# A mixture-of-experts kernel after attention: the first shared pair begun inside the last attention group, the last routing in seven pieces, and the shared pairs split four and four instead of six and two

## What was changed

- Six shared pairs first and two last become four and four (EARLY 6 to 4).
- The row scatters that stood in the last attention group from its step 5 on leave it: one follows each late projection on GpSimd, the rest follow behind those.
- The transposes of pair 0 stand ahead of the last weighted sums (`pv`) of attention, and its `up` ahead of the last group's transposes (`norm`). For this, the PSUM banks of the pipeline are laid in another order.
- The late routing has seven pieces in slots of their own: gate, route, hits, shares, rank, counts, tiles, with the list behind them.
- The first three late weight loads are issued after the last score matmul instead of after the last weighted sum. The low parts of the last three of the seven late weights are made by GpSimd instead of VectorE. The late splits stand in iterations -1 to 2 instead of 0 to 4.
- All sixteen pad writes are issued in one run, right behind the load of the third routed pair; before, two stood behind each load from the third on.
- The first eight scatters of the last block are interleaved with the first three choices of rows on GpSimd. A shared pair's update of `x1` waits for the scatters of its own block alone.

```diff
@@ -58,7 +58,7 @@
 NSHP = NT // 2
-EARLY = NSHP - TH // 2
+EARLY = NSHP // 2
 NFULL = ((GROUPS - 1) * HALF * TOPK - NE * (P - 1)) // P // 4 * 4
@@ -451,16 +451,26 @@
                       if 0 <= s - lag < TH])
-    steps += [[("gate", b, q)], [("route", b, q)], [("rank", b, q)], [("list", 1)]]
+    steps += [[("gate", b, q)], [("route", b, q)], [("hits", b, q)], [("shares", b, q)], [("rank", b, q)],
+              [("counts", 1)], [("tiles", 1)], [("list", 1)]]
     return steps
-SEQ = plan()
+def scatters_last(seq):
+    first = seq.index(("st", NK - 1, 5, 0))
+    late = [item for item in seq[first:] if item[0] == "scat"]
+    return [item for n, item in enumerate(seq) if n < first or item[0] != "scat"], late
+SEQ, SCAT_LATE = scatters_last(plan())
+LAST_PV, LAST_EVAC, LAST_NORM = [[i for i in SEQ if i[0] == kind][-1] for kind in ("pv", "evac", "norm")]
+LAST_ST = [i for i in SEQ if i[0] == "st"][-1]
 STEPS_LATE = rows_steps()
...
-SLOTS = dict(zip([(i, second) for i in range(-2, 3) for second in range(2)][:9] + [(3, 0), (4, 0)], STEPS_LATE))
+SLOTS = dict(zip([(i, second) for i in range(-2, 6) for second in range(2)], STEPS_LATE))
@@ -476,13 +486,21 @@
 PV_NO, EVAC_NO = count("pv"), count("evac")
+def last_pv(slot):
+    return max(n for n in PV_NO.values() if (n - 1) % NPROB == slot)
 PROJ_NO, CP_NO, LN_NO = count("proj"), count("cp"), count("ln")
...
 LASTCP, LASTGATE = ("cp", B - 1, TT - 1), ("gate", B - 1, NHALF - 1)
-LAST_AT = {0: LASTU[0:2], 1: LASTU[2:4], 3: LASTU[4:6], 4: LASTU[6:]}
+LAST_AT = {-1: LASTU[0:2], 0: LASTU[2:4], 1: LASTU[4:6], 2: LASTU[6:]}
+LOW_DVE = 4
 BASE, TOP = 16512, 229344
@@ -652,11 +670,11 @@
         psR = pb("psR", [P, HALF], F32, moe)
+        psR2 = pb("psR2", [P, HALF], F32, moe)
+        psY = pb("psY", [P, 2, HALF], F32, moe)
         psX = pb("psX", [P, 2, KC, P], F32, moe)
         psG = pb("psG", [P, 2, 2, P], F32, moe)
-        psR2 = pb("psR2", [P, HALF], F32, moe)
-        psY = pb("psY", [P, 2, HALF], F32, moe)
         moe.close()
...
@@ -894,9 +913,11 @@
+            sp.wait_ge(s_T, T_NO[LAST_ST])
+            for u in LASTU[0:3]:
+                load_weights(u)
             sp.wait_ge(s_pv, len(PV_NO))
-            for u in LASTU[0:4]:
-                load_weights(u)
+            load_weights(LASTU[3])
@@ -932,8 +953,9 @@
                     sp.dma_start(xs[:, n % NXS, t, :], xs_dram[bass.ds(rows[2 * (n % 2) + t], P), :]).then_inc(s_xs[n % NXS], 16)
-                if 0 <= n - NXS + 1 < NE // 2:
-                    pads(2 * (n - NXS + 1))
+                if n == NXS - 1:
+                    for e0 in range(0, NE, 2):
+                        pads(e0)
@@ -1057,8 +1079,17 @@
             nc.gpsimd.memset(w_[:, :, :], 0.0).then_inc(s_gzero, 1)
+            left = list(SCAT_LATE)
             for item in LATE:
                 run(item)
+                if item[0] == "cp" and left:
+                    run(left.pop(0))
+            for item in left:
+                run(item)
+            for n, u in list(enumerate(LASTU))[LOW_DVE:]:
+                hi, lo, raw = weight_part(u)
+                pool.wait_ge(s_whi2, n + 1)
+                nc.gpsimd.tensor_tensor(lo, raw, hi.bitcast(F32), ALU.subtract).then_inc(s_wlo2p, 1)
@@ -1083,9 +1114,9 @@
-            for n in range(NSCAT):
-                scatter_rows(B - 1, NHALF - 1, n)
             for n in range(AHEAD):
+                for k in range(n * NSCAT // AHEAD, (n + 1) * NSCAT // AHEAD):
+                    scatter_rows(B - 1, NHALF - 1, k)
                 choose(n)
@@ -1219,9 +1250,6 @@
-            for item in SEQ:
-                run(item)
             def split_rows(m):
@@ -1271,11 +1299,17 @@
+            for item in SEQ:
+                if item == LAST_EVAC:
+                    act.wait_ge(s_pv, last_pv(0))
+                    split_rows(0)
+                run(item)
             act.wait_ge(s_pv, len(PV_NO))
                     scaled(i - 2)
-                if i + 2 < NPAIR:
+                if 0 < i + 2 < NPAIR:
                     split_rows(i + 2)
@@ -1314,6 +1348,23 @@
             nc.vector.memset(nu[:, :], 0.0)
+            def route_hits(tiles):
+                idf = x1row[:, tiles, ID]
+                link(nc.vector.tensor_tensor(
+                    hit[:, :, :, :], iota_b[:, :].unsqueeze(1).unsqueeze(1).to_broadcast([P, TH, TOPK, NE]),
+                    idf.unsqueeze(3).to_broadcast([P, TH, TOPK, NE]), ALU.is_equal))
+                with nc.allow_low_precision("0 or 1 and their sums below 2, exact in bf16"):
+                    nc.vector.tensor_reduce(out=pick[:, :, :], in_=hit[:, :, :, :].rearrange("p i k e -> p i e k"),
+                                            op=ALU.add, axis=AX_X).then_inc(s_pick, 1)
+            def route_shares(tiles):
+                link(nc.vector.tensor_reduce(out=tsum[:, :, 0], in_=top[:, :, 0:TOPK], op=ALU.add, axis=AX_X))
+                link(nc.vector.reciprocal(trec[:, :, :], tsum[:, :, :]))
+                nc.vector.scalar_tensor_tensor(out=x1row[:, tiles, WT], in0=top[:, :, 0:TOPK], scalar=0.5,
+                                               in1=trec[:, :, :].to_broadcast([P, TH, TOPK]), op0=ALU.mult, op1=ALU.mult)
             def run(item):
@@ -1413,19 +1464,18 @@
                     link(last)
-                    idf = x1row[:, tiles, ID]
-                    link(nc.vector.tensor_copy(idf, idx[:, :, 0:TOPK]))
-                    link(nc.vector.tensor_tensor(
-                        hit[:, :, :, :], iota_b[:, :].unsqueeze(1).unsqueeze(1).to_broadcast([P, TH, TOPK, NE]),
-                        idf.unsqueeze(3).to_broadcast([P, TH, TOPK, NE]), ALU.is_equal))
-                    with nc.allow_low_precision("0 or 1 and their sums below 2, exact in bf16"):
-                        nc.vector.tensor_reduce(out=pick[:, :, :], in_=hit[:, :, :, :].rearrange("p i k e -> p i e k"),
-                                                op=ALU.add, axis=AX_X).then_inc(s_pick, 1)
-                    link(nc.vector.tensor_reduce(out=tsum[:, :, 0], in_=top[:, :, 0:TOPK], op=ALU.add, axis=AX_X))
-                    link(nc.vector.reciprocal(trec[:, :, :], tsum[:, :, :]))
-                    nc.vector.scalar_tensor_tensor(out=x1row[:, tiles, WT], in0=top[:, :, 0:TOPK], scalar=0.5,
-                                                   in1=trec[:, :, :].to_broadcast([P, TH, TOPK]), op0=ALU.mult, op1=ALU.mult)
+                    link(nc.vector.tensor_copy(x1row[:, tiles, ID], idx[:, :, 0:TOPK]))
+                    if item not in LATE:
+                        route_hits(tiles)
+                        route_shares(tiles)
+                elif kind in ("hits", "shares"):
+                    _, b, q = item
+                    t0 = tile_of(b, q * TH)
+                    (route_hits if kind == "hits" else route_shares)(slice(t0, t0 + TH))
+                elif kind == "counts":
+                    tile_counts(True)
+                elif kind == "tiles":
+                    tile_rows(True)
                 elif kind == "rank":
@@ -1438,8 +1488,10 @@
                     nc.vector.tensor_copy(slotu[:, h, :, :], slots[:, :, :]).then_inc(s_slot, 1)
-                    if item[1] == B - 1:
-                        tile_list(item)
+                    if item[1] == B - 1 and item not in LATE:
+                        dve.wait_ge(s_Sfree, S_NO[item])
+                        tile_counts(False)
+                        tile_rows(False)
                 elif kind == "list":
...
@@ -1542,9 +1592,7 @@
                     n = shared_pair(m)
-                    if n == 0 or n >= EARLY:
-                        for h in range(GROUPS - 1 if n == 0 else GROUPS):
-                            dve.wait_ge(s_scat[h], 16 * TH * TOPK)
+                    dve.wait_ge(s_scat[2 * n // TH], 16 * TH * TOPK)
                     for t, s in enumerate((s_y0, s_y1)):
@@ -1557,12 +1605,18 @@
+            for item in SEQ:
+                if item == LAST_NORM:
+                    dve.wait_ge(s_pv, last_pv(1))
+                    low_rows(0)
+                run(item)
             for i in range(-2, NPAIR + 2):
...
                     scaled(i - 2)
-                if i + 2 < NPAIR:
+                if 0 < i + 2 < NPAIR:
                     low_rows(i + 2)
@@ -1577,6 +1631,8 @@
                 for u in LAST_AT.get(i, ()):
+                    if u not in LASTU[0:LOW_DVE]:
+                        continue
                     hi, lo, raw = weight_part(u)
@@ -1798,12 +1854,6 @@
-            for item in SEQ:
-                run(item)
-            pe.wait_ge(s_Sfree, BEFORE_LATE["S"])
-            pe.wait_ge(s_Tfree, BEFORE_LATE["T"])
-            pe.wait_ge(s_evac, NK)
             experts = {}
@@ -1835,7 +1885,8 @@
                     pe.wait_ge(s_wlob, len(BORDER))
-                    pe.wait_ge(s_wlo2, len(LASTU))
+                    pe.wait_ge(s_wlo2, LOW_DVE)
+                    pe.wait_ge(s_wlo2p, len(LASTU) - LOW_DVE)
```

(21 more changed lines are left out.)

## The computation

```python
x = L0_attn_x                                   # (2, 1024, 256) float32
x = _layernorm(x + attn(x))                     # 16 query heads, 4 key/value heads, width 16, causal
x = _layernorm(x + ffn(x))

def ffn(x):
    logits = jnp.einsum('ed,btd->bte', gate_w, x)        # 16 experts
    scores = jax.nn.sigmoid(logits) + gate_b
    weights, indices = jax.lax.top_k(scores, 4)
    weights = weights / weights.sum(-1, keepdims=True)
    shared_out = silu(x @ w1_shared) * (x @ w3_shared) @ w2_shared
    # per expert e: silu((x @ w1[e]) * (x @ w3[e])) @ w2[e], hidden width 176
    routed_out = sum over the four chosen experts, weighted
    return shared_out + routed_out
```

## Baseline

| | |
|---|---|
| time, median of 3 runs | 612.8 us (609.04 to 615.32) |
| the profiled execution | 605.17 us, its span 603.4 us |
| PE busy | 546.9 us (91%) |
| PEld busy | 364.3 us (60%) |
| DVE busy | 434.8 us (72%) |
| ACT busy | 354.2 us (59%) |
| POOL busy | 305.1 us (51%) |
| mean granted clock | 0.967 |

### Profiler output for the unedited kernel

The page is one execution under the profiler, slowest core; times in us unless marked ns, Lnnn a source line. Parts: engine busy times, 40 slices in busy tenths (PEclk is TensorE's granted clock), DMA queues, the critical chain, the costliest instruction groups (busy, mean ns, idle before and its releaser), DMA issues.

```text
span 603.4 us, 12327 instructions
## 1 busy us (share of the span) xinstructions
PE 546.9 (91%) x3799; PEld 364.3 (60%) x3799; DVE 434.8 (72%) x1109; ACT 354.2 (59%) x791; POOL 305.1 (51%) x479
## 2 busy tenths in 40 slices
PE   8989999999998999999997786999889999999671
PEld 4636443443543354345421675898789999999550
DVE  2478989899996399898950379876557777777583
ACT  3435777767667787866786363464455566555132
POOL 5133368222184475327768312467777777777231
PEclk9989999999999799999998799899989999999996
DMA  5851591701422731101312323445444433341592
GB/s 145 157 98 19 122 253 36 119 0 26 77 94 88 132 53 51 49 1 65 101 45 92 114 82 92 135 149 172 127 130 132 133 119 107 113 140 40 197 405 95
DMA packets 53743, 64.97 MB, mean 108 GB/s; under 512 B 8123, under 2 KB 47438, under 8 KB 53680
## 3 DMA queue, kind: packets, MB, share of 16 engines
q1 hardware_dynamic: 45952, 46.45, 30.3%
q0 software_dynamic: 7104, 17.60, 8.3%
q10 hardware_dynamic: 624, 0.13, 0.1%
HBM read 32.49 MB, written 25.76 MB: 97 GB/s over the span
## 4 chain that ended last, share of the span: by engine, by line
PE 57%; DVE 12%; POOL 9%; issue 8%; ACT 6%; DMA 5%; SPq 1%; POOLq 0%; ACTq 0%; DVEq 0%
PE psH L1855 11%; PE psS L1679 7%; PE psO L1664 7%; PE psT L1649 7%; POOL xs_scratch L1001 4%; DVE MX L1358 3%; PE psS L1741 3%; PE psX L1823 3%; PE psG L1866 3%; ACT prob L1122 2%; DMA wA_raw<-in_L_ffn_w_routed_dram 2%; POOL y_scratch L1082 2%; PE psS L1684 2%; DMA y_scratch<-ys,dst 2%; POOL prob L1030 1%
## 5 line engine op out<-in xcount | busy, mean ns | idle before, releaser
L1122 ACT ACTIVATE prob<-psT 128x512 f32<-128x512 f32 (+3 forms) x384 | 163.6, 497 | 64.7 <-PE psT L1649 63.8
L1358 DVE TENSOR_REDUCE MX<-psS 128x1 f32<-128x512 f32 (+3 forms) x344 | 181.9, 595 | 9.8 <-PE psS L1679 5.4
L1649 PE MATMUL psT<-QS,KS 98*128 98x512 bf16 (+3 forms) x384 | 105.1, 333 | 5.6 <-ACT prob L1122 3.4
L1679 PE MATMUL psS<-KS,QS 96*128 96x512 bf16 (+3 forms) x384 | 106.4, 329 | 1.0 <-DVE MX L1358 0.3
L1082 POOL DMA_INDIRECT y_scratch<-ys,dst x80 | 81.5, 1019 | 37.0 <-POOL dst L1075 19.6
L1001 POOL DMA_INDIRECT xs_scratch<-x1row,slotu x64 | 63.5, 993 | 57.9 <-DVE slotu L1440 40.6
L1664 PE MATMUL psO<-prob,V 128*32 128x512 f32 (+3 forms) x768 | 84.0, 511 | 5.8 <-POOL prob L1030 5.5
L1855 PE MATMUL psH<-wU,xh 128*128 (+1 forms) x384 | 82.0, 335 | 1.0 <-issue 0.8
L1030 POOL TENSOR_SCALAR_AFFINE_SELECT prob<-prob 128x512 f32<-128x512 f32 x64 | 40.9, 640 | 70.1 <-ACT prob L1122 69.8
L1649 PEld LDWEIGHTS psT<-QS,KS 98*128 98x128 bf16 x384 | 34.4, 98 | 60.0 <-ACT prob L1122 38.5
L1855 PEld LDWEIGHTS psH<-wU,xh 128*128 128x128 f32 x384 | 62.7, 190 | 2.1 <-issue 2.0
(11 more groups left out here) (255 smaller groups left out, 1009.6 us busy)
## 6 DMA issues: line engine op xcount, KB each, us to landing
xs<-xs_scratch SPq DMA_DIRECT2D x80, 134.0 KB, 2.1
y<-y_scratch SPq DMA_DIRECT2D x16, 512.0 KB, 10.8
QS<-qp SPq DMA_DIRECT2D x48, 128.0 KB, 4.2
wU_raw<-in_L_ffn_w_routed_dram SPq DMA_DIRECT2D x32, 176.0 KB, 3.3
xs_scratch<-padrow SPq DMA_DIRECT2D x1, 2144.0 KB, 12.1
xs_scratch<-padrow SPq DMA_DIRECT2D x16, 134.0 KB, 2.0
x1row<-in_L_attn_x_dram SPq DMA_DIRECT2D x4, 512.0 KB, 6.2
out_dram<-x1row SPq DMA_DIRECT2D x8, 256.0 KB, 4.0
```

The lines of the kernel that those rows point to most:

```text
L1122: nc.scalar.activation(prob[:, step % NPROB, h, 0:HALF - c0], ps[:, 0:HALF - c0], ACT.Exp).then_inc(s_Tfree, 1)
L1358: nc.vector.tensor_reduce(out=MX[:, c0 // HALF, heads[0]:heads[-1] + 1, i - TH * q], in_=src, op=ALU.max, axis=AX_X).then_inc(s_Sfree, 1)
L1649: mm(ps[:, 0:HALF - c0], KS[b][:, g, j * P:(j + 1) * P], QS[:, QAT[(k // 2) % NSLOT], g % 2 * G + h, c0:HALF], start=True, stop=True).then ...
L1679: last = mm(ps[:, e * dist:e * dist + cols], QS[0:ROWS, QAT[(k // 2) % NSLOT], g % 2 * G + h, (i - TH * q) * P:(i - TH * q + 1) * P], KS[b ...
```

## Measured

The edit cost 2.9% of the run time.

The changed kernel takes 629.3 us (median of ten runs) against 609.6 us (median of ten) for the kernel before: a ratio of 1.0294, 95% interval 1.0254 to 1.0334, about 18 us slower. The profiled executions have spans of 626.4 and 603.4 us, 23.0 us apart.

A forecast was written before the change was run, and what follows sets the result against it. It took GpSimd at attention's end, VectorE's row and routing work, then a DMA wait behind the last routed pair as bounds; 17 us gains less 14.5 us waits, stated as 3 to 6 us gained, gave 608 us, between 597 and 618.

The forecast's parts named there:

- 17 us of gains: Forecast savings: 8 us from moved shared pairs, 4 us around attention's end, 5 us from earlier weight loads and seven pieces.
- 14.5 us of new waits: Forecast losses: about 3.5 us for the first routed rows, about 10 us behind the pads, 1 us for lower clock.
- The run of pads: On the queue ahead of the fourth routed pair's load: TensorE idles about 10 us, plus 1 us for the clock.
- 12.5 us of issuing: Eight groups of two pads, 0.90 us issue and 0.67 us setup each, hold the queue about 12.5 us.
- 2 us of slack: At the fourth routed pair's load, the pipeline was taken to have some 2 us of slack against the pads.
- the way to the other side: Strongest slower case: late counts and crowded DMA, fourth routed pair waits 18 us or more, 619 us; slower by over 1%: 0.20.
- The split: Two shared pairs moved from front to back: 8.0 us less work in front, none of it coming back at the end.
- 3.5 us of new wait: Behind the late gate: first routed rows load late, their transposes come right behind four shared pairs, about 3.5 us wait.
- the room for two more pairs: At the end, 560.40 to 573.09 us: 12.7 us taken to fit two pairs and their drain, 11 to 12 us.
- The first pair inside attention: At attention's end: pair 0's transposes and `up` fill waits; with scatters taken out, 4 us gained for both.
- The 2.24 us wait on GpSimd: In the last attention group: taking the scatters out was to free most of this wait.
- The earlier weight loads and the seven pieces: In late routing and its weights, with less on VectorE: may give 5 us more.

## Looking back

### Why the prediction was wrong

Forecast were 608 us, between 597 and 618, by 17 us of gains less 14.5 us of new waits. Measured were 629.3 us against 609.6 us. The direction was wrong, and the time lies outside the range. The forecast's own sum also did not come out: 17 less 14.5 is 2.5 us gained, and not the "3 to 6" that led to 608 us.

**The main cause.** Two of the change's edits make it slower, and each was isolated. The changed kernel is 17.9 us slower than the kernel before (ratio 1.0294). With the sixteen pad writes two at a time again (one load later) and the four/four split kept, the ratio was 1.0130: issuing the pads in one run costs 10.0 us. With the split back at six and two as well it was 0.9986, the time of the kernel before: the split costs 8.8 us more. Each of the two costs is uncertain by some 4 us. The other edits of the change together come to between 3.3 us gained and 1.6 us lost: nothing that can be told.

**The run of pads: the right mechanism, too small a size.** The forecast saw that the pads stand on SyncE's queue ahead of the fourth routed pair's load, and put the wait at 10 us plus 1 us for the clock. It was 17.8 us. Its own terms, 12.5 us of issuing plus the landing less 2 us of slack, already give more than 10 us. The run was 14.2 us long and not 12.5 us: between two pairs of pads 0.89 to 1.28 us passed instead of the 0.67 us taken from the kernel before. Landing took 3.1 us behind it. And the 2 us of slack did not exist: the pads' row numbers were ready at 387.4 us, the run began at 388.10 us, and TensorE had nothing more to do at 387.83 us. SyncE had stood waiting for these numbers for 17.8 us, with the third pair's load long issued; in the kernel before that wait was 7.6 us. So the run was placed behind a late value, and what was missing in the sum is when the value comes. During the run the DMA engines were busy 63% of the time and each pad landed in 2.1 us, which points to the issuing, one after the other, as the cost. The Trainium skill says in "DMA: Bandwidth & Descriptors", section "Anatomy of one DMA — SWDGE (gpsimd) path", that any semaphore wait happens on the issuing sequencer ahead of the dispatch; the trace agrees, since nothing left SyncE's queue between 369.66 us and 388.10 us. Taking the run away gave back 10.0 us and not 17.8 us: a wait of 4.2 us for GpSimd's first choice stood right behind it, and further small ones behind that.

The prediction named as the way to the other side that the counts come late and the pads crowd the DMA, with a wait of 18 us and 619 us. The late counts and the wait came about; crowding is not shown, as a pad landed 2.1 us after its issue against 1.9 us in the kernel before. It still was 10 us short, because the split failed too.

**The split: the term with the wrong sign.** Two shared pairs moved to the end were to save 8.0 us in front, less 3.5 us of new wait, and to cost nothing at the end. With the pads out of the way, four and four was 8.8 us slower than six and two; the two traces, 9.5 us apart, have 3.1 us of it by the start of the `y4` loads and 6.4 us behind it.

- In front, the two pairs had been filling time that now is waited through. With the pads later, the fourth routed pair's transposes run at 390.40 us with four and four and at 390.70 us with six and two: all of the 8 us is gone by there, and by the seventh pair four and four is 3.1 us behind (405.78 against 402.69 us). It waits 4.0 us for the first routed rows behind the late gate (the 3.5 us of the forecast), 2.8 us ahead of the first routed pair's products, and 4.2 us for the fourth pair's rows, 11.0 us in all. None of these three waits is in the six/two trace, which has 3.9 us more of others, for VectorE. The profile names no engine for the 2.8 us; the code waits there for the low parts of the weights that the change gave to GpSimd, and in three traces the products begin 1.0 to 1.1 us after the last of these parts is done (379.15 us behind 378.11 us in the changed kernel). Since the routing is placed by iteration, the waits that come first also hold the routing itself: the last block's scatters started at 384.1 us with four and four and at 376.6 us with six and two.
- At the end, the forecast read the room for two more pairs as 12.7 us, from the last routed pair's scaling at 560.40 us to TensorE's sum at 573.09 us, a stretch in which TensorE and VectorE have little to do. TensorE was busy 9.0 us of it and VectorE 6.2 us, and that sum was the second one. The rows of the first had landed and VectorE began its sums at 568.11 us; it had worked until 565.5 us, and this idle time was 2.6 us. Two further pairs, 8 us, thus push the final sums back: from the start of the `y4` loads to the first sum it was 3.8 us before and 9.1 us after, and to the end 39.1 us and 45.7 us.

**The first pair inside attention, 4 us forecast with the scatters taken out: no gain shown.** With the pair moved back behind attention, in the kernel with six and two and the pads later, the time was 609.3 us and the ratio to the kernel before the same as with the pair inside, 0.9986 both, uncertain by 3 us. A gain of 4 us is outside that, one of 2 us is not. In the changed kernel the pair's products ran at about half the clock (four of them 1.51 us instead of 0.88 us), ahead of the last group's transposes, which moved from 334.5 to 339.8 us. The 2.24 us wait on GpSimd, most of which was to go, stayed at 2.26 us: the scatters still in the last group, back to back up to 327.9 us in the trace after, stood ahead of the selection that TensorE waited for; only those behind it were gone.

**The earlier weight loads and the seven pieces, 5 us forecast: not seen.** The kernel with every edit but the run and the split took 608.9 us against 608.3 us, ratio 0.9986, interval 0.9946 to 1.0026, so that at most 3.3 us were gained by all of them with the pair inside. Which of them gain and which lose inside this sum was not tried, but for the first pair.

**An idle stretch also costs the clock.** The granted clock between 388 and 406 us is 0.60 of full speed, and the next four transposes take 1.08 us instead of 0.60 us, at about 1.2 instead of 2.4 GHz; those of the following pair, at 411.17 us, take 0.60 us again. Between these two it is 5.57 us, and 3.99 us from there to the pair behind; the forecast had 1 us for this. "TensorE: Matmul & The Clock Gate" of the Trainium skill says, in "What's actually happening", that the throttled state is the default and activity lifts it; the trace agrees.

Would the run of pads alone have been harmless? In the kernel before, with nothing else changed, the same run (13.85 us long) made 610.0 us, ratio 1.0026, interval 0.9978 to 1.0075: no cost that can be told, and at most 4.6 us. There it began at 375.04 us, the fourth pair's load was issued at 389.12 us and its rows were used at 393.31 us, without a wait. With the new routing and six and two the run began at 383.31 us, TensorE waited 5.65 us for the fourth pair's rows, and the run cost 7.5 us. So its price goes by its place relative to the first rows asked for behind it more than by its length, which was nearly the same.

### What to carry to other kernels

An in-order queue that waits for a late value and then issues many small DMAs delays every load behind them by the wait, the issuing and the landing: add these up from when the value is ready, here at some 0.9 us per DMA with its share of a register load, and compare with when the rows behind are asked for. Before moving filler work from one stage to another, look for what the filler hides where it stands, and measure the room at the new place on the engine that binds there: to the first consumer that starts, not to one that the chain of waits happens to pass through. Where a chain of row work is tied to iterations of a pipeline, every wait of the pipeline ahead of it delays it too, and with it the loads that depend on it.

### What the runs showed of the hardware

- Sixteen writes of 134 KB from SyncE, with a register load for every two, take 13.9 to 14.5 us to issue in three kernels. In the changed kernel each lands 2.1 us after its own issue and the DMA engines are 63% busy (203 GB/s). I had expected 12.5 us: the stretch between two pairs of writes took 0.89 to 1.28 us there and 0.67 us between a load and two writes in the kernel before.
- Removing a wait of 4.2 us at one pair changed the time by less than the measurement resolves (1.011 against 1.013, uncertain by 4 us); in the two traces the lead of 3.3 us at the fourth routed pair is gone at the tenth, by 418 us.
